# Moving the doubling of the keys' operand rows from VectorE to ScalarE, in pieces of four heads, and the identity's cast to an earlier place

## The chip, the cores and the metric

One Trainium2 chip, eight cores, each running the same program on its own data. The time is the device time of the slowest core in microseconds (us). Runs are compared by their median.

## The reference

One transformer layer on x of 2048 rows and 256 columns: causal attention with 16 heads of width 16, then a mixture of eight experts of which each row uses two.

```python
Q = (X @ Wq.T + bq).reshape(B, S, H, d_head) * scale     # X = layernorm(x)
K = (X @ Wk.T + bk).reshape(B, S, H, d_head) * scale
V = (X @ Wv.T + bv).reshape(B, S, H, d_head)
scores = where(causal, einsum('bqhd,bkhd->bhqk', Q, K), -inf)
x = x + einsum('bhqk,bkhd->bqhd', softmax(scores), V).reshape(B, S, D) @ Wo.T + bo
# h = layernorm(x); w, sel = top 2 of h @ Wr, softmax over the two
x = x + sum over e of gate[e] * (h @ We[e] + be[e])
```

Everything is float32 outside; the scores must be accurate to float32, which is why the kernel splits queries and keys into three bf16 parts.

## The kernel before, in words

Core i takes the query rows i, i+8, i+16, ... (256 rows, two blocks of 128) and all 2048 keys. No core talks to another. Keys and values for all 2048 rows are made on every core, in four chunks of 512 rows.

**Stage 1, projections** (up to about 63 us). For each chunk: VectorE takes moments and normalises (`moments`, `normalise`), TensorE transposes (`T`), ScalarE copies the transposed rows out of PSUM, TensorE multiplies by Wk (`K`) and Wv (`V`). A key tile is cut into three bf16 parts: ScalarE makes the high part ("cut", L695), VectorE the rest (L842), ScalarE the middle part ("mid", L703), GpSimd or, from chunk 1 on, VectorE the low part (L850). SP stores the parts to DRAM (L434) and gathers them back (L422) into the operand `Ko`, in which the six products of parts stand under each other as rows 0 to 95. Rows 0 to 31 are gathered as the pair (high, middle). Rows 32 to 63 are the same 32 rows again: instead of a third gather, VectorE copies them (`double`, L954), one instruction for eight heads. Rows 64 to 95 are gathered too. GpSimd puts ones in rows 96 to 98 (L1034), one memset for each chunk. ScalarE copies values out of PSUM into `Vg` (L684).

**Stage 2, row maxima.** The softmax needs a row's maximum. TensorE multiplies queries and keys (L521, item `M`, named by head group of four heads, query block of 32 and key chunk), and VectorE reduces each bank (L889, or L894 with the causal mask, which reads `tri`). There is a ring of three PSUM banks (`MB`) for this, so TensorE can be three items ahead of VectorE and no more. When all maxima of a head group are there, VectorE folds them (L856), GpSimd splits them in bf16 parts (L1007 to L1010), TensorE turns them with the bf16 identity `id_b` (L532, item `turn`), and ScalarE places them as three more rows of the query operand (L711). `id_b` is cast from `id_f` by VectorE (L974) just ahead of its first maximum.

**Stage 3, attention units.** There are 48 units, each one head group by 256 keys: sixteen for the first query block (four in each of four groups), then 32 for the second. A unit n has its scores (L618, eight matmuls into one of two PSUM tiles `ST`), exponentials on ScalarE (L741 for units at the causal edge, two instructions of shrinking width, L744 for whole ones, 1024 wide), on edge units a mask by GpSimd (L1016, L1017), and three units later its values (L639). The scores of unit n wait for the exponentials of unit n-2. Between them stand maxima of later groups, so stage 2 runs on inside stage 3. Units 0 to 15 are all edge units; unit 16 is the first whole one.

**Stage 4**, from about 110 us on, mixed with stage 3: output projection, second layernorm, gates and experts.

The order of all this is one list written by hand (`schedule`, `ORDER`). Every engine walks the same list and takes what is its own, so the place of an item sets its place in each queue. Engines wait for each other by semaphores. `double` increments `doubled` once for each copy; TensorE waits for it at the first maximum of a chunk and half of the heads (`FIRST_OF_KEYS`, L514 to L517). The four chunks' doublings stand: chunk 0 ahead of the keys of chunk 3, chunk 1 after the last near maxima, chunk 2 in unit 5, chunk 3 at the start of unit 10.

Of the kernel before, what the change touches and what calls it, by code (L numbers as in the profile page):

```python
# [126 lines left out]
    return [("mid", c, f) for f in range(FC)]  # L127


def values_of(c):  # L130
    return [("V", c, n) for n in range(TC // 2)]

# [7 lines left out]
def schedule():  # L140

    own, jobs = OWN_JOB, CHUNK_JOBS
    order = [("moments", jobs[0]), ("norm", jobs[0]), ("moments", own)] + transposes(0) + [("norm", own)] + keys(0)[:1]
    order += [("moments", jobs[1]), ("TQ",)] + keys(0)[1:] + cuts(0)[:1] + [("Q", 0), ("norm", jobs[1])] + cuts(0)[1:]
    order += middles(0)[:1] + [("Q", 1), ("cut", 0), ("cut", 1)] + middles(0)[1:] + values_of(0)[:1]
    order += [("mid", 0), ("mid", 1)] + transposes(1) + [("gather", 0), ("moments", jobs[2])] + values_of(0)[1:]
    order += keys(1)[:1] + [("gather queries",), ("moments", jobs[3]), ("norm", jobs[2])] + keys(1)[1:] + cuts(1)
    order += transposes(2) + middles(1) + values_of(1)[:1] + [("norm", jobs[3])] + keys(2) + cuts(2)  # L160
    order += transposes(3) + [("ones",), ("gather", 1)] + middles(2) + values_of(1)[1:] + [("double", 0)] + keys(3) + cuts(3)
    near = [m for g in range(NG) for m in maxima(0, g, range(0, 2))]
    far = [maxima(0, g, range(2, SB)) for g in range(NG)]
    first, second, third, fourth = values_of(2) + values_of(3)
    order += [first] + near[:3] + middles(3) + [("gather", 2), ("late",), ("gather", 3)] + near[3:6] + [second] + near[6:] + [("double", 1)]
    order += far[0][:2] + [third] + far[0][2:] + [fourth] + far[1][:2] + [("turn", 0, 0)] + far[1][2:]

    at = [[] for _ in range(NU)]
    at[1].append(("turn", 0, 1))
    for g, (start, end) in enumerate([(0, 2), (3, 5)]):  # L170
        spread(at, far[g + 2], start, end)
        at[end + 3].append(("turn", 0, g + 2))
    early = [[m for m in maxima(1, g) if m[3] < NC - 1] for g in range(NG)]
    late = [[m for m in maxima(1, g) if m[3] == NC - 1] for g in range(NG)]
    for g, (start, end) in enumerate([(6, 12), (13, 19), (20, 27), (28, 35)]):
        spread(at, early[g] + late[g], start, end)
        at[end + 2].append(("turn", 1, g))
    at[17].append(("xb",))
    at[5].append(("double", 2))
    at[10].insert(0, ("double", 3))  # L180
    for (qb, g), n in LAST_UNIT.items():
        if n + PV_LAG + 4 < NU:
            at[n + PV_LAG + 2].append(("D", qb, g))
            at[n + PV_LAG + 4].append(("B", qb, g))
    first = BLOCK_JOBS[0]
    for n, items in [(23, [("W3", 0), ("W", 0)]), (24, [("norm", first)]), (27, [("T2", 0)]), (29, [("L", 0)]),
                     (30, [("gexp", 0)]), (31, [("gate", 0)]), (34, [("GT", 0)])]:
        at[n] += items
    at[NU - 6].append(("E", 0, 0))
    for n in range(NU):  # L190
        order.append(("S", n))
        if n >= PV_LAG:
            order.append(("PV", n - PV_LAG))
        order += at[n]
    order += [("PV", NU - 3), ("E", 0, 1), ("PV", NU - 2), ("PV", NU - 1)]

    last = QB - 1
    own = [("E", last, e) for e in range(E)]
    order += [("E", 0, 2), ("D", last, NG - 1), ("E", 0, 3), ("B", last, NG - 1), ("W3", last), ("W", last)]
    order += [("norm", BLOCK_JOBS[last])] + [("E", 0, e) for e in range(4, E)] + [("T2", last), ("GB", 0)]  # L200
    order += [("L", last), ("gexp", last), ("gate", last)]
    order += own[:5] + [("GT", last)] + own[5:7] + [("GB", last)] + own[7:]
    return order
# [20 lines left out]
LAST_SUMS = [[i for i in ORDER if i[:2] in (("E", qb), ("GB", qb))][-1] for qb in range(QB)]  # L224
FOLDS = {maxima(qb, g)[-1]: (qb, g) for qb in range(QB) for g in range(NG)}
FIRST_M = [i for i in DVE_ITEMS if i[0] == "M"][0]
FIRST_OF_KEYS = {(c, f): [i for i in DVE_ITEMS if i[0] == "M" and i[3] == c and HG * i[1] // HF == f][0]
                 for c in range(NC) for f in range(FC)}


def build_program(nc, X, Xq, WqT, WkT, WvT, WoT, bq, bk, bv, bo, Wr, We, be, ident, sumsel, trimask, edgemask, out):
    ctx = ExitStack()
    with ctx:
# [227 lines left out]
        def _(pe):  # L461
# [45 lines left out]
            def result(item, bank):  # L507
                if item[0] == "M":
                    _, g, b, c = item
                    f = HG * g // HF  # L510
                    if item == FIRST_M:

                        pe.wait_ge(q_ops, 16 * TERMS)
                    if item == FIRST_OF_KEYS[c, f]:  # L514

                        pe.wait_ge(k_rest[c], 16 * len(K_REST))
                        pe.wait_ge(doubled, FC * c + f + 1)  # L517

                    w = min(CW, KB * (b + 1) - CW * c)
                    for j in range(HG):  # L520
# [139 lines left out]
        def _(act):  # L660
# [72 lines left out]
            def exps(n):  # L733
# [10 lines left out]
                    last = nc.scalar.activation(probs[:, n % P_SLOTS, :, :, :], ST[n % 2][:, :, :, :], ACT.Exp, scale=SCALE)  # L744
                last.then_inc(exp_done, 1)

            for item in ORDER:
                if item == ("norm", CHUNK_JOBS[0]):
                    normalise_half()
                elif item in COPIED:  # L750
                    copy_out(item)
                elif item[0] == "cut":
                    split_high(split_item(item))
                elif item[0] == "mid":
                    split_middle(split_item(item))
                elif item[0] == "S":
                    exps(item[1])
                elif item[0] == "PV":
                    for (qb, g), end in LAST_UNIT.items():
                        if end == item[1]:  # L760
                            read_sums(qb, g)
                elif item[0] == "turn":
                    place_maxima(item)
                elif item[0] == "T2":
                    read_turned(item[1])
                elif item[0] == "gexp":
                    gate_exp(item[1])
                elif item[0] == "GT":
                    read_gates(item[1])

        @block.vector
        def _(dve):
# [173 lines left out]
                    nc.vector.tensor_tensor(y[:, qb, :], bank[:, 0:F], y[:, qb, :], ALU.add).then_inc(read_dve, 1)  # L946
                    dve.wait_ge(read_dve, DVE_ITEMS.index(item) + 1)

            def double(c):

                dve.wait_ge(k_pair[c], 16 * len(K_PAIR))
                for f in range(FC):
                    heads = slice(HF * f, HF * (f + 1))
                    nc.vector.tensor_copy(Ko[PAIR:2 * PAIR, c, heads, :], Ko[0:PAIR, c, heads, :]).then_inc(doubled, 1)  # L954

            for item in ORDER:
                if item[0] == "double":
                    double(item[1])
                elif item[0] == "moments":
                    tiles, _, loaded = jobs[item[1]]  # L960
                    moments(item[1], tiles, loaded)
                elif item[0] == "norm":
                    tiles, outs, _ = jobs[item[1]]
# [6 lines left out]
                    low(split_item(item))  # L970
                elif item in DVE_ITEMS:
                    if item == FIRST_M:
                        dve.wait_ge(id_loaded, 16)
                        nc.vector.tensor_copy(id_b[:, :], id_f[:, :]).then_inc(consts_ready, 1)  # L974
                        dve.wait_ge(masks_loaded, 32)
                        dve.wait_ge(pool_consts, 1)
                    stream(item)
# [124 lines left out]
```

## Time and profile before

| | |
|---|---|
| median of 3 runs | 169.09 us (168.22 to 170.7) |
| profiled execution | 169.67 us; span of its slowest core (core 1) 167.6 us |
| spans of the cores | 161.8 to 167.6 us |
| mean granted TensorE clock | 0.868 (core 1) to 0.932 (core 5) |
| busy share, core 1: TensorE, VectorE, ScalarE, GpSimd | 87%, 69%, 42%, 44% |

The span is the time from the first to the last instruction of a core; the run's time has about two microseconds more around it. The busy shares are averages over stages with different limits. TensorE's busy time includes stretches at half of its clock, in which the same matmuls take twice as long, so a high share alone doesn't say that it has much to do.

### The profile page before, as it was taken

The numbers are of one execution on the slowest core, as the hardware profiler recorded it, in microseconds if no ns is written. First come the engines' busy times: TensorE is split into PE (matmuls) and PEld (weight loads), VectorE is DVE, ScalarE is ACT, GpSimd is POOL, SyncE is SP. The second block draws the span as 40 slices with busy tenths as digits, with TensorE's granted clock in tenths as the row PEclk, the third lists the DMA queues.
The fourth block names the chain that finished last, engine by engine and source line by source line (L and its number), as shares of the span: only waits on it lengthen the run. The fifth ranks groups of instructions, "written<-read, shape, count | busy, mean of one in ns | idle before, by whom it ended". The sixth has DMA issues, their size and how long they took to land.

```text
span 167.6 us, 4467 instructions; the slowest of 8 cores (161.8 to 167.6 us)
## 1 busy us (share of the span) xinstructions
PE 146.3 (87%) x1788; PEld 95.0 (57%) x1788; DVE 115.1 (69%) x305; ACT 69.8 (42%) x142; POOL 73.1 (44%) x129
## 2 busy tenths in 40 slices
PE   7979798997048697997998999999999999998993
PEld 2347646564024544663754666765765677867771
DVE  2658997789993747639487678889789611155892
ACT  3137457473111025361532417646655878500100
POOL 8414670399940013859473760371352190711000
PEclk9999999999956789555555559999999999999999
DMA  4598257976939898900000000000000000000000
GB/s 141 141 295 267 97 189 190 217 223 155 260 116 262 166 223 198 338 22 0 6 0 4 0 4 0 4 0 4 4 4 0 6 4 0 6 0 4 31 0 31
DMA packets 12628, 15.12 MB, mean 90 GB/s; under 512 B 2008, under 2 KB 11872, under 8 KB 12000
## 3 DMA queue, kind: packets, MB, share of 16 engines
q1 hardware_dynamic: 12608, 14.84, 33.2%
q8 instruction: 14, 0.23, 0.6%
q14 instruction: 6, 0.05, 0.1%
HBM read 11.03 MB, written 3.80 MB: 89 GB/s over the span
## 4 chain that ended last, share of the span: by engine, by line
PE 56%; DVE 23%; issue 8%; DMA 5%; ACT 3%; SPq 2%; POOL 2%; DVEq 0%; POOLq 0%
PE OB L639 12%; PE ST L618 10%; PE MB L521 9%; PE ST L573 7%; PE ST L503 5%; DMA x_sb<-in_X 5%; DVE Ko L954 5%; DVE pm L889 4%; DVE st L790 3%; PE ST L494 2%; PE MB L545 2%; DVE x_sb L820 2%; DVE rest L842 2%; PE OB L573 2%; PE MB L540 2%
## 5 line engine op out<-in xcount | busy, mean ns | idle before, releaser
L521 PE MATMUL MB<-Ko,Qo 96*32 96x512 bf16 (+1 forms) x320 | 32.1, 441 | 11.5 <-DVE pm L894 7.3
L889 DVE TENSOR_REDUCE pm<-MB 128x1 f32<-128x512 f32 x48 | 31.5, 686 | 13.4 <-PE MB L521 13.1
L741 ACT ACTIVATE x_sb<-ST 128x512 f32<-128x512 f32 (+3 forms) x64 | 22.7, 409 | 25.3 <-PE ST L618 24.7
L618 PEld LDWEIGHTS ST<-Qo,Ko 99*128 99x128 bf16 x384 | 22.5, 109 | 11.9 <-issue 6.9
L639 PE MATMUL OB<-x_sb,Vg 128*32 128x128 f32 (+7 forms) x768 | 28.2, 274 | 0.0
L618 PE MATMUL ST<-Qo,Ko 99*128 99x128 bf16 (+7 forms) x384 | 27.6, 219 | 0.0
L1016 POOL TENSOR_SCALAR x_sb<-x_sb 128x128 f32<-128x128 f32 x32 | 18.6, 580 | 16.2 <-ACT x_sb L741 16.2
L894 DVE CUSTOM_DVE_ANT_0 junk<-MB,tri 128x256 bf16<-128x256 f32 (+1 forms) x32 | 17.9, 656 | 7.7 <-PE MB L521 7.7
L744 ACT ACTIVATE x_sb<-ST 128x1024 f32<-128x1024 f32 x16 | 16.2, 1024 | 10.3 <-PE ST L618 10.3
L639 PEld LDWEIGHTS OB<-x_sb,Vg 128*32 128x32 f32 x768 | 17.7, 122 | 4.2 <-issue 1.0
L521 PEld LDWEIGHTS MB<-Ko,Qo 96*32 96x32 bf16 x320 | 9.3, 107 | 17.2 <-DVE pm L894 7.9
L1034 POOL MEMSET Ko<- 3x4096 f32 x4 | 16.0, 3992 | 6.7 <-DVE x_sb L820 6.5
L503 PE MATMUL ST<-wv,xT 128*128 128x256 f32 x64 | 18.7, 444 | 0.0
L1007 POOL CAST mparts<-mr 128x4 bf16<-128x4 f32 x8 | 2.6, 323 | 34.3 <-DVE mr L856 34.3
L503 PEld LDWEIGHTS ST<-wv,xT 128*128 128x128 f32 x64 | 13.6, 221 | 3.7 <-issue 1.6
L1017 POOL TENSOR_TENSOR x_sb<-x_sb,edge 128x128 f32<-128x128 f32 x32 | 14.6, 455 | 2.7
L954 DVE COPY Ko<-Ko 32x4096 bf16<-32x4096 bf16 x8 | 15.6, 1983 | 0.1
L494 PE MATMUL ST<-xT,wk 128*128 128x512 f32 x32 | 14.7, 597 | 0.8 <-ACT xT L684 0.8
L991 POOL TENSOR_TENSOR rs<-ve,neg_half 128x4 f32<-128x4 f32 (+2 forms) x7 | 5.9, 842 | 16.5 <-DVE ve L795 16.4
L573 PE MATMUL ST<-xT 128*128 128x256 f32 x48 | 12.0, 387 | 0.0
L684 ACT ACTIVATE Vg<-ST 128x512 f32<-128x512 f32 x8 | 4.8, 596 | 15.5 <-PE ST L503 15.5
L494 PEld LDWEIGHTS ST<-xT,wk 128*128 128x128 f32 x32 | 5.8, 190 | 6.8 <-issue 6.3
(100 smaller groups left out, 173.1 us busy)
## 6 DMA issues: line engine op xcount, KB each, us to landing
Ko<-k_parts SPq DMA_DIRECT2D x16, 256.0 KB, 5.2
k_parts<-parts_k SPq DMA_DIRECT2D x8, 384.0 KB, 4.6
xT<-in_We SPq DMA_DIRECT2D x8, 256.0 KB, 5.2
x_sb<-in_X SPq DMA_DIRECT2D x3, 512.0 KB, 8.3
Qo<-q_parts SPq DMA_DIRECT2D x6, 128.0 KB, 5.8
x_sb<-in_X SPq DMA_DIRECT2D x2, 256.0 KB, 2.9
q_parts<-parts_q SPq DMA_DIRECT2D x2, 192.0 KB, 2.7
xq<-in_Xq SPq DMA_DIRECT2D x1, 256.0 KB, 5.1
```

The costliest lines, as they stand in the source:

```text
L494: last = nc.tensor.matmul(bank, wk[:, a, P * f:P * (f + 1)], xT[:, a, CW * c:CW * (c + 1)], start=(a == 0), stop=(a == FC - 1))
L503: last = nc.tensor.matmul(bank[:, D * t:D * (t + 1)], xT[:, a, row:row + P], wv[:, a, :], start=(a == 0), stop=(a == FC - 1))
L521: last = nc.tensor.matmul(bank[BQ * j:BQ * (j + 1), 0:w], Qo[0:SR, (HG * g + j) % HF, f, BQ * b:BQ * (b + 1)], Ko[0:SR, c, HG * g + j, 0:w ...
L573: last = nc.tensor.matmul(bank[:, 0:F], xT2[:, qb, a, :], we_sb[:, a, F * e:F * (e + 1)], start=(a == 0), stop=(a == FC - 1))
L618: last = nc.tensor.matmul(ST[n % 2][:, k, j, 0:P - q0], Ko[0:SX, (kt + k) // TC, h, row:row + P], Qo[0:SX, h % HF, h // HF, P * qb + q0:P ...
L639: last = nc.tensor.matmul(OB[VW * j:VW * (j + 1), q0:P], Vg[:, kt + k, slot_of(g, j), :], probs[:, n % P_SLOTS, k, j, 0:P - q0], start=(kt ...
L741: last = nc.scalar.activation(probs[:, n % P_SLOTS, k, :, 0:w], ST[n % 2][:, k, :, 0:w], ACT.Exp, scale=SCALE)
L744: last = nc.scalar.activation(probs[:, n % P_SLOTS, :, :, :], ST[n % 2][:, :, :, :], ACT.Exp, scale=SCALE)
L889: nc.vector.tensor_reduce(first, bank[:, 0:w], AX.X, ALU.max).then_inc(read_dve, 1)
L894: nc.vector.tensor_tensor_reduce(out=junk[:, k % M_RING, 0:w], in0=bank[:, 0:w], in1=tri[:, CW - w:CW], scale=1.0, scalar=NEG, op0=ALU.add ...
L954: nc.vector.tensor_copy(Ko[PAIR:2 * PAIR, c, heads, :], Ko[0:PAIR, c, heads, :]).then_inc(doubled, 1)
L1016: link(nc.gpsimd.tensor_scalar(block_, block_, BIG, None, ALU.min))
```

## The change

VectorE's `double` is taken out. ScalarE gets a `double` that copies rows 0 to 31 of `Ko` to rows 32 to 63 for four heads instead of eight, so there are sixteen copies of 2048 elements a row where there were eight of 4096. The items stand at new places in the order: chunk 0's four pieces around the keys and cuts of chunk 3, chunk 1's around the value projections of chunks 2 and 3, chunk 2's one at the end of each of the units 2 to 5, chunk 3's one at the start of each of the units 8 to 11. TensorE waits for a head group's piece rather than for a half. The cast of the identity moves ahead of the moments of chunk 2.

```diff
+def doubles(c):
+    return [("double", c, g) for g in range(NG)]
...
-    order += ... + values_of(1)[1:] + [("double", 0)] + keys(3) + cuts(3)
+    order += ... + values_of(1)[1:] + keys(3)[:1] + doubles(0)[:2] + keys(3)[1:]
+    order += cuts(3)[:1] + doubles(0)[2:3] + cuts(3)[1:] + doubles(0)[3:]
...
-    order += [first] + near[:3] + middles(3) + [("gather", 2), ("late",), ("gather", 3)] + near[3:6] + [second] + near[6:] + [("double", 1)]
-    order += far[0][:2] + [third] + far[0][2:] + [fourth] + far[1][:2] + [("turn", 0, 0)] + far[1][2:]
+    order += [first] + near[:3] + middles(3) + [("gather", 2), ("late",), ("gather", 3)] + near[3:6] + [second] + near[6:] + doubles(1)[:1]
+    order += far[0][:2] + [third] + doubles(1)[1:3] + far[0][2:] + [fourth] + doubles(1)[3:] + far[1][:2] + [("turn", 0, 0)]
+    order += far[1][2:]
...
-    at[5].append(("double", 2))
-    at[10].insert(0, ("double", 3))
+    for g in range(NG):
+        at[2 + g].append(("double", 2, g))
+        at[8 + g].insert(0, ("double", 3, g))
...
-                    if item == FIRST_OF_KEYS[c, f]:
+                    if item == FIRST_OF_KEYS[c, g]:
                         pe.wait_ge(k_rest[c], 16 * len(K_REST))
-                        pe.wait_ge(doubled, FC * c + f + 1)
+                        pe.wait_ge(doubled, NG * c + g + 1)
...
+            def double(c, part):            # on ScalarE
+                if part == 0:
+                    act.wait_ge(k_pair[c], 16 * len(K_PAIR))
+                heads = slice(HG * part, HG * (part + 1))
+                nc.scalar.activation(Ko[PAIR:2 * PAIR, c, heads, :], Ko[0:PAIR, c, heads, :], ACT.Copy).then_inc(doubled, 1)
...
-            def double(c):                  # on VectorE
-                dve.wait_ge(k_pair[c], 16 * len(K_PAIR))
-                for f in range(FC):
-                    heads = slice(HF * f, HF * (f + 1))
-                    nc.vector.tensor_copy(Ko[PAIR:2 * PAIR, c, heads, :], Ko[0:PAIR, c, heads, :]).then_inc(doubled, 1)
...
+                    if item[1] == CHUNK_JOBS[2]:
+                        dve.wait_ge(id_loaded, 16)
+                        nc.vector.tensor_copy(id_b[:, :], id_f[:, :]).then_inc(consts_ready, 1)
                     moments(item[1], tiles, loaded)
...
                     if item == FIRST_M:
-                        dve.wait_ge(id_loaded, 16)
-                        nc.vector.tensor_copy(id_b[:, :], id_f[:, :]).then_inc(consts_ready, 1)
                         dve.wait_ge(masks_loaded, 32)
```

## Rows read from the trace of the kernel before

**Rows 1.** Page, part 2, 40 equal slices: the granted TensorE clock in tenths.

```profile
PEclk9999999999956789555555559999999999999999
```

**Rows 2.** Cores: span and mean granted clock.

```profile
core 0: 163.6 us, clock 0.922
core 1: 167.6 us, clock 0.868
```

**Rows 3.** Windows, core 1: busy us (count) per engine, granted clock, DMA share, GB/s.

```profile
63.80:94.30 30.50, 27.97 (x406) 16.85 (x402) 20.61 (x46) 12.41 (x34) 19.23 (x42) 0.54 0.27 74
```

**Rows 4.** Timeline of VectorE, core 1: start, us, what, [idle before].

```profile
36.14 8.42 DVE L954 COPY Ko<-Ko 32x4096 bf16<-32x4096 bf16 x2
44.60 1.41 DVE L842 SCALAR_TENSOR_TENSOR rest<-ST,bqk,parts_k 128x512 f32<-128x512 f32 x2
45.92 2.18 DVE L974 CAST id_b<-id_f 128x128 bf16<-128x128 f32 x1
...
75.45 2.35 DVE L954 COPY Ko<-Ko 32x4096 bf16<-32x4096 bf16 x2
```

**Rows 5.** Timeline of TensorE, core 1, 38 to 60 us.

```profile
38.44 1.89 PE L503 MATMUL ST<-wv,xT 128*128 128x256 f32 x8
...
48.19 1.26 PE L521 MATMUL MB<-Ko,Qo 96*32 96x512 bf16 x12 [7.31 <-DVE pm L894]
49.38 3.67 PE L503 MATMUL ST<-wv,xT 128*128 128x256 f32 x8
...
55.99 3.59 PE L503 MATMUL ST<-wv,xT 128*128 128x256 f32 x8
```

**Rows 6.** Timeline of GpSimd, core 1, 30 to 50 us.

```profile
31.88 16.14 POOL L1034 MEMSET Ko<- 3x4096 f32 x4 [6.51 <-DVE x_sb L820]
```

**Rows 7.** Lines by form, ScalarE, core 1: xcount, busy us, mean ns.

```profile
L744 ACT ACTIVATE x_sb<-ST 128x1024 f32<-128x1024 f32 x16 | 16.2, 1024 | 10.3 <-PE ST L618 10.3
...
L703 ACT ACTIVATE parts_k<-rest 128x512 bf16<-128x512 f32 x8 | 4.8, 633 | 6.6 <-DVE rest L842 6.6
...
L703 ACT ACTIVATE parts_q<-rest 128x256 bf16<-128x256 f32 x2 | 0.7, 408 | 0.0
```

**Rows 8.** Timeline of ScalarE, core 1, 33 to 101 us.

```profile
35.21 0.60 ACT L684 ACTIVATE Vg<-ST 128x512 f32<-128x512 f32 x1
...
63.23 0.59 ACT L711 ACTIVATE Qo<-MB 3x512 bf16<-3x512 f32 x1 [0.51 <-PE MB L532]
...
93.49 0.82 ACT L741 ACTIVATE x_sb<-ST 128x384 f32<-128x384 f32 x2 [1.48 <-PE ST L618]
...
100.62 1.02 ACT L744 ACTIVATE x_sb<-ST 128x1024 f32<-128x1024 f32 x1 [2.39 <-PE ST L618]
```

**Rows 9.** Timeline of ScalarE, core 5, 85 to 96 us.

```profile
89.32 0.82 ACT L741 ACTIVATE x_sb<-ST 128x384 f32<-128x384 f32 x2 [1.48 <-PE ST L618]
...
94.89 1.02 ACT L744 ACTIVATE x_sb<-ST 128x1024 f32<-128x1024 f32 x1 [1.14 <-PE ST L618]
```

**Rows 10.** Timeline of ScalarE, core 0, 36 to 98 us.

```profile
37.46 0.60 ACT L684 ACTIVATE Vg<-ST 128x512 f32<-128x512 f32 x1
...
96.70 1.02 ACT L744 ACTIVATE x_sb<-ST 128x1024 f32<-128x1024 f32 x1 [1.14 <-PE ST L618]
```

**Rows 11.** Timeline of VectorE, core 1, 17 to 22 us.

```profile
19.88 1.39 DVE L790 BATCH_NORM_STATS2 st<-x_sb 128x6 f32<-128x256 f32 x4
```

**Rows 12.** Timeline of GpSimd, core 1, 17 to 22 us.

```profile
19.91 1.16 POOL L998 TENSOR_TENSOR parts_k<-rest,parts_k 128x512 bf16<-128x512 f32 x1 [1.55 <-ACT parts_k L703]
```

**Rows 13.** Timeline of TensorE, core 5, 85 to 96 us.

```profile
90.61 0.56 PE L618 MATMUL ST<-Qo,Ko 99*128 99x64 bf16 x8
...
94.23 0.62 PE L618 MATMUL ST<-Qo,Ko 99*128 99x128 bf16 x8
```

**Rows 14.** Timeline of TensorE, core 1, 90 to 101 us.

```profile
94.77 0.56 PE L618 MATMUL ST<-Qo,Ko 99*128 99x64 bf16 x8
...
99.55 1.03 PE L618 MATMUL ST<-Qo,Ko 99*128 99x128 bf16 x8
```

More of the change, by code:

```diff
@@ L160, in schedule @@
     order += transposes(2) + middles(1) + values_of(1)[:1] + [("norm", jobs[3])] + keys(2) + cuts(2)
-    order += transposes(3) + [("ones",), ("gather", 1)] + middles(2) + values_of(1)[1:] + [("double", 0)] + keys(3) + cuts(3)
+    order += transposes(3) + [("ones",), ("gather", 1)] + middles(2) + values_of(1)[1:] + keys(3)[:1] + doubles(0)[:2] + keys(3)[1:]
+    order += cuts(3)[:1] + doubles(0)[2:3] + cuts(3)[1:] + doubles(0)[3:]
     near = [m for g in range(NG) for m in maxima(0, g, range(0, 2))]
@@ L226 @@
 FIRST_M = [i for i in DVE_ITEMS if i[0] == "M"][0]
-FIRST_OF_KEYS = {(c, f): [i for i in DVE_ITEMS if i[0] == "M" and i[3] == c and HG * i[1] // HF == f][0]
-                 for c in range(NC) for f in range(FC)}
+FIRST_OF_KEYS = {(c, g): [i for i in DVE_ITEMS if i[0] == "M" and i[3] == c and i[1] == g][0]
+                 for c in range(NC) for g in range(NG)}
 def build_program(nc, X, Xq, WqT, WkT, WvT, WoT, bq, bk, bv, bo, Wr, We, be, ident, sumsel, trimask, edgemask, out):
@@ L749, in _ @@
                     normalise_half()
+                elif item[0] == "double":
+                    double(item[1], item[2])
                 elif item in COPIED:
@@ L947, in stream @@
                     dve.wait_ge(read_dve, DVE_ITEMS.index(item) + 1)
-            def double(c):
-                dve.wait_ge(k_pair[c], 16 * len(K_PAIR))
-                for f in range(FC):
-                    heads = slice(HF * f, HF * (f + 1))
-                    nc.vector.tensor_copy(Ko[PAIR:2 * PAIR, c, heads, :], Ko[0:PAIR, c, heads, :]).then_inc(doubled, 1)
             for item in ORDER:
-                if item[0] == "double":
-                    double(item[1])
-                elif item[0] == "moments":
+                if item[0] == "moments":
                     tiles, _, loaded = jobs[item[1]]
+                    if item[1] == CHUNK_JOBS[2]:
+                        dve.wait_ge(id_loaded, 16)
+                        nc.vector.tensor_copy(id_b[:, :], id_f[:, :]).then_inc(consts_ready, 1)
                     moments(item[1], tiles, loaded)
```

## The prediction

> **What bounds the kernel now.** I read four views of the profile in this order: the spans and clocks of all cores, the granted clock along the span, the chain of waits between 36 and 49 us, and the timelines of each engine around it.
>
> The kernel is finished when its slowest core is: core 1 here, 167.6 us, four more than core 0 [rows 2]. The clock row shows where cores differ: each digit is 4.19 us; it is high in the projections, at half in the slice from 46 us, comes back, is at half again from 67 us on core 1, and is full from about 100 us on [rows 1]. From unit 16 of the attention (the first one with a whole 1024-wide exponential) every core needs the same time: core 1 starts that exponential at 100.62 and ends at 167.6, core 0 starts it at 96.70 and ends at 163.6 [rows 2, 8, 10], 67.0 and 66.9 us. So the question is one alone: when does the latest core reach unit 16? The change touches nothing behind it.
>
> Ahead of it there are two stretches that matter. The first is a hole in TensorE's work of 7.31 us that ends at 48.19 [rows 5]. VectorE makes it: its two copies of key rows for chunk 0 take 8.42 us, the two rests of chunk 3 another 1.41, and the cast of the identity 2.18 before the first maximum is read out of its bank [rows 4]. The same copies take 2.35 us for two later on. The difference is GpSimd, which clears its rows of the same tile from 31.88 to 48.02 in four memsets [rows 6]; the cast ends when the last memset does. After the hole TensorE is at the lower level (1.2 GHz): the eight value matmuls of 1.89 us take 3.67 and 3.59 [rows 5]. By the Trainium skill (SBUF — State Buffer, its reading of the port diagram) a VectorE instruction in a two-port mode and a GpSimd instruction lock each other out for a whole instruction while ScalarE has ports of its own; the trace agrees. ScalarE is not touched by the memsets in the trace: a value copy at 35.21, inside them, takes its usual 0.60 us [rows 8].
>
> The second stretch is units 0 to 13, edge units, 63.8 to 94.3 us on core 1: TensorE 27.97 of 30.50 us busy, VectorE 20.61, ScalarE only 12.41, mean granted clock 0.54 [rows 3]. Two pairs of copies on VectorE lie in it, the first at 75.45 for 2.35 us [rows 4].
>
> **The change part by part.** *One ScalarE copy.* 32 rows of 2048 bf16 elements. No such form is in the trace. Nearest are the other copies: 256 elements take 408 ns and 512 take 633 [rows 7], 0.88 ns an element, so 2048 cost 0.633 + 1536 x 0.88 = 1.98 us; the 1024-wide exponential has 1024 ns [rows 7], twice that 2.05. Instructions that follow each other overlap a little, so I take 1.9. Bounds: 1.02, if packed bf16 went at double rate, and four times 633 ns, 2.53. Sixteen are 30 us of ScalarE in place of the 15.6 us that VectorE spends on eight (8.42 + three pairs of about 2.4). Page figures (the Trainium skill, ScalarE: Activation LUTs, "What ACT_TABLE_LOAD costs") would make it 0.186 + 2048 x 0.833 ns = 1.89 us, an estimate that would leave the sum where it is.
>
> *Chunk 0, 35 to 50 us.* Clock of core 1. ScalarE ends its value copy at 35.8 [rows 8]. Then in its queue: two copies to 39.6, the high part 0.69 to 40.3, a copy to 42.2, high part to 42.9, a copy to 44.8, a value copy 0.6 to 45.4, the two middles 1.3 to 46.7. (0.6 and 0.7 are what a 512-wide ScalarE operation takes [rows 7, 8].) VectorE, now free, makes the second rest at 42.9 to 43.6 and reads the three waiting maxima at about 0.4 to 0.7 each, to 45.0, where it started them behind a cast that ended at 48.1 [rows 4]. TensorE fills the next three banks meanwhile and starts the third pair of value projections at about 45.4 instead of 49.38 [rows 5]: 4.0 us earlier. Behind the waiting ScalarE stand the middles, then VectorE's lows, SP's stores and its gathers of chunks 2 and 3 and the late weights; the middles end at 46.7, about where they did, and the lows no longer stand behind the cast, so all of SP's queue is about a microsecond earlier. The memsets lose their two blockers and end by 48 at the latest, wanted only at unit 0.
>
> *Chunk 1, 50 to 62 us.* The hole is 3 to 4 us long instead of 7.3 and the clock row already has its half level from 46 us [rows 1], so I take the low price: value projection 3.6, to 49.1. ScalarE: copy 0.6, chunk 1's first piece 1.9, to 51.6; TensorE's maximum that needs it and the next value projection start at 51.9 instead of 55.99 [rows 5]. It ends at 55.5 at the low clock or 53.8 at the full one. Now ScalarE is the chain: value copy 0.6, two pieces 3.8, value copy 0.6, the last piece 1.9, and only then the first placing of maxima: 55.5 + 6.9 = 62.4, or 60.7. It was at 63.23 [rows 8]. Of four microseconds 0.8 to 2.5 are left; I take 61.5.
>
> *Units 0 to 13.* ScalarE's 12.41 us of work [rows 3] grow by eight pieces to 12.4 + 15.2 = 27.6 us, in strict order: a unit's scores wait for the exponential two units before. With 1 us of waits and the placing itself (0.6) unit 13's exponentials end at 61.5 + 0.6 + 27.6 + 1.0 = 90.7. Before they ended at 93.49 + 0.82 = 94.3 on core 1 and 90.1 on core 5 [rows 8, 9]. So ScalarE becomes the bound in here and it makes a core with a good clock slightly slower and core 1 faster. VectorE's 4.8 us of copies are gone and were the cause of TensorE's waits for free banks. Scores of unit 14 start when unit 12's exponentials end, 89.9. From there to unit 16's scores it is 94.23 - 90.61 = 3.6 us at a good clock [rows 13] or 99.55 - 94.77 = 4.8 at the low one [rows 14], and 0.7 to 1.1 us more to its exponential [rows 9, 14, 8]: 94.2 to 95.8. I take 95.0.
>
> *The slowest core.* Core 0 runs 37.46 - 35.21 = 2.25 us behind core 1 at the start of this [rows 8, 10] (its inputs land later), and a chain on ScalarE keeps that: 97.25. Plus 66.9 is 164.1.
>
> *The cast.* It moves ahead of chunk 2's moments, where VectorE starts at 19.88 and GpSimd at 19.91 a blocking 1.16 us [rows 11, 12]. VectorE is first by 0.03 us: price 0.2 us. If it comes second, 1.2 to 2.2 us (2.18 was its blocked time [rows 4]), on the path, because this is where TensorE waits for normalised rows. The gain from having it away from 45.9 is in the chunk 0 term. The finer waits (four heads) add no instruction of note on TensorE; without them the maxima of the second group would wait as they do now.
>
> **The sum.** 164.1 + 0.2 = 164.3, and outside the span lie 169.67 - 167.6 = 2.1 us: 166.4, or 3.3 less than the profiled execution, which itself is 0.6 above the median of the runs shown. I predict a median of 166.2 us (-1.7%). About 2% is what a measurement can tell from no change: 165.7 and 172.5 are the borders.
>
> **The rivals.**
> *The clock stays up* (0.25). If the shorter hole keeps TensorE at 2.4 GHz, both value projections take 1.89, unit 0 comes 2.7 us earlier still, and the last lap 0.8 less: 162.7. For it: in the rows the clock is still full when the hole opens, and the new hole is half as long. Against: 3 us of it stay.
> *The low clock lasts* (0.18). With ScalarE as bound, TensorE's work from unit 2 to 13 is thinned out; if it is then at the low level for three more units past 16, each pays three stretches of 1.03 - 0.62 = 0.41 us [rows 13, 14]: 3 x 1.2 = 3.7, 170.
> *The copy is dearer, and slower results* (0.09). Fifteen pieces lie on the chain (three, four, eight above). Each 0.1 us on a piece is 1.5 us at the end: at 2.09 us a piece nothing is won, at 2.32 the kernel is 2% slower, and at 2.53 it takes 166.2 + 15 x 0.63 = 175.7. The rows put it under that. A page speaks the same way: the Trainium skill (ScalarE: Activation LUTs, "Rules for kernel authors") wants plain arithmetic on VectorE, up to three times faster in bf16.
> *The change opens nothing* (0.08): the maxima in chunk 0 wait for something else (a gather not landed, the cast blocked at 19.9 by 2 us), and the time stays at 168 to 170.
> My own forecast has 0.40 and a range of its own of 164.8 to 168.2.
>
> **How the numbers follow.** Faster: 0.25 from the clock rival and a third of the forecast, 0.38. Slower: the dear copy and the tail of the lasting clock, 0.11. The same: 0.51. The range takes in most of the clock rival below and of the lasting clock above: 163.0 to 170.8.
>
> **What would show it.** Copies at 1.9 us on ScalarE and none on VectorE; first maxima read at about 44 us, not 46 to 48; the third value pair near 45.4; the first placing at 60.7 to 62.4; ScalarE nearly unbroken from there to unit 13, its idle time ended by TensorE only in units 6 to 8; unit 16 at 95 on a typical core and 97 on the latest; 66.9 us behind it. It is wrong if the piece costs over 2.1 us, if TensorE is still the bound of units 2 to 13, or if the clock differs behind unit 16.

## The result and the profile after

The changed kernel takes 177.86 us (median of four runs, 176.22 to 187.04) against 169.43 for the kernel before: ratio 1.047, 95% interval 1.031 to 1.063. It is slower by 4.7%, where 1.7% faster was forecast. The profiled execution took 176.22 us, its slowest core 174.4. In some executions of any of these kernels the cores of one die run at a lower clock and the time is some per cent longer; the ratios that stand with an interval leave such executions out.

Page of the changed kernel, core 1: TensorE's row of part 1 (busy us, share, instructions), and the clock row of part 2, 40 slices of 4.36 us.

```profile
PE 151.6 (87%) x1788; PEld 97.8 (56%) x1788; DVE 100.1 (57%) x297; ACT 99.9 (57%) x158; POOL 67.5 (39%) x129
...
PEclk9999999999555895755555555599999999999999
```

TensorE is busy five microseconds longer with the same 1788 matmuls, so part of the loss is clock: the last stretch at the half level goes from the slice at 74 us to the one that ends at 113, where it went from 67 to 100 before [rows 1].

I cut every core's span at two instructions that the prediction used: the first placing of maxima, and the exponential of unit 16. The start of the first cut is the second value copy of chunk 1 (35.21 us on core 1 before), so that late inputs don't count. Medians over the eight cores, with the range:

| | value copy to first placing | placing to unit 16 | unit 16 to the end |
|---|---|---|---|
| before | 27.8 (26.7 to 28.1) | 33.6 (31.4 to 37.4) | 66.9 (66.9 to 67.4) |
| changed | 26.4 (26.0 to 27.9) | 40.1 (39.7 to 40.8) | 68.4 (67.0 to 71.1) |

The first part gains 1.4 us and the units lose 6.5. The end falls in two groups, which its median hides: 67.0 to 67.1 us on four cores, 69.7 to 71.1 on the other four, among them the slowest. The first 12 us behind unit 16's exponential tell why, on core 1 (71.0) and then on core 3 (67.1), as windows (per engine busy us and count, in the order TensorE, its weight loads, VectorE, ScalarE, GpSimd; then granted clock, DMA share, GB/s):

```profile
103.36:115.36 12.00, 12.00 (x182) 7.79 (x183) 6.70 (x16) 5.58 (x8) 1.12 (x5) 0.62 0.01 1
101.88:113.88 12.00, 12.00 (x259) 8.16 (x259) 10.84 (x29) 7.70 (x14) 5.00 (x13) 1.00 0.01 3
```

TensorE has no idle time in either, but its clock is 0.62 in one and 1.00 in the other. All four cores with the long end have 0.61 to 0.74 there, all four with the short one 0.99 or 1.00. So the loss behind unit 16 is one of clock.

ScalarE of the changed kernel, core 1, timeline (start, length, what, [idle before, what ended it]):

```profile
35.82 3.71 ACT L759 ACTIVATE Ko<-Ko 32x2048 bf16<-32x2048 bf16 x2
...
61.20 1.91 ACT L759 ACTIVATE Ko<-Ko 32x2048 bf16<-32x2048 bf16 x1
63.14 0.59 ACT L718 ACTIVATE Qo<-MB 3x512 bf16<-3x512 f32 x1
...
73.17 1.91 ACT L759 ACTIVATE Ko<-Ko 32x2048 bf16<-32x2048 bf16 x1
75.11 0.82 ACT L748 ACTIVATE x_sb<-ST 128x384 f32<-128x384 f32 x2
75.95 0.59 ACT L718 ACTIVATE Qo<-MB 3x512 bf16<-3x512 f32 x1
76.66 1.91 ACT L759 ACTIVATE Ko<-Ko 32x2048 bf16<-32x2048 bf16 x1
78.59 0.61 ACT L748 ACTIVATE x_sb<-ST 128x256 f32<-128x256 f32 x2
79.08 0.29 ACT L738 ACTIVATE O_sb<-OB 128x128 f32<-128x128 f32 x1
...
82.13 1.03 ACT L748 ACTIVATE x_sb<-ST 128x512 f32<-128x512 f32 x2 [2.48 <-PE ST L625]
...
85.12 0.59 ACT L718 ACTIVATE Qo<-MB 3x512 bf16<-3x512 f32 x1
87.00 0.82 ACT L748 ACTIVATE x_sb<-ST 128x384 f32<-128x384 f32 x2 [1.28 <-PE ST L625]
...
103.36 1.02 ACT L751 ACTIVATE x_sb<-ST 128x1024 f32<-128x1024 f32 x1 [2.39 <-PE ST L625]
```

Every piece (L759) takes 1.91 us. From 67 to 79 us ScalarE never rests, and the placing (L718) and the reading of sums (L738) stand in the same queue behind pieces. Then it stands idle for 2.48 and 1.28 us, waiting for TensorE's scores. TensorE on the same core:

```profile
45.58 3.78 PE L510 MATMUL ST<-wv,xT 128*128 128x256 f32 x8
...
52.41 3.78 PE L510 MATMUL ST<-wv,xT 128*128 128x256 f32 x8
...
63.83 0.59 PE L625 MATMUL ST<-Qo,Ko 99*128 99x128 bf16 x8 [2.52 <-ACTq L721]
...
76.59 0.62 PE L528 MATMUL MB<-Ko,Qo 96*32 96x512 bf16 x4 [2.53 <-ACT Qo L718]
...
79.51 1.03 PE L646 MATMUL OB<-x_sb,Vg 128*32 128x128 f32 x16 [1.99 <-ACT O_sb L738]
...
85.77 0.59 PE L547 MATMUL MB<-sel,O_sb 128*128 128x4 f32 x2 [1.65 <-ACT Qo L718]
```

The third pair of value projections starts at 45.58, as forecast, instead of 49.38 [rows 5]; at the low clock, as forecast. But TensorE then stands four times for ScalarE, where in the kernel before it had no such wait from 55 to 105 us: 2.52 us at unit 0 for the first placing, 2.53 before a maximum (L528), 1.99 before values (L646) and 1.65 before a sum (L547). None of them is a wait for exponentials. A `turn` takes one of the three banks of the maxima, and that bank is free again only when ScalarE has placed it; a group's first values wait until ScalarE has read the sums of the group before. TensorE works in order, so the scores of the next unit stand behind such a wait, and that is what ScalarE is idle for afterwards. The two engines wait in turn.

The stretch of [rows 3] and the one at the low clock, core 1, as windows:

```profile
63.80:94.30 30.50, 23.88 (x364) 14.94 (x368) 13.42 (x31) 25.30 (x37) 13.17 (x32) 0.57 0.22 66
75.00:112.00 37.00, 31.71 (x428) 19.81 (x432) 17.82 (x42) 23.08 (x39) 13.35 (x31) 0.50 0.01 2
```

Beside [rows 3], ScalarE has gone from 12.41 to 25.30 us of 30.50 and VectorE from 20.61 to 13.42, and TensorE from 27.97 to 23.88: less was done in the same time. The second row is 37 us at the lower level (1.2 GHz) throughout, with TensorE busy for 31.7 of them.

The cast at its new place cost what was forecast, first VectorE's and then GpSimd's row:

```profile
19.82 0.21 DVE L970 CAST id_b<-id_f 128x128 bf16<-128x128 f32 x1
19.96 1.39 DVE L806 BATCH_NORM_STATS2 st<-x_sb 128x6 f32<-128x256 f32 x4
```

```profile
19.86 1.19 POOL L1006 TENSOR_TENSOR parts_k<-rest,parts_k 128x512 bf16<-128x512 f32 x1 [1.55 <-ACT parts_k L710]
```

It begins 0.04 us ahead of GpSimd and takes 0.21.

### The profile page after: what moved, and what is told of

It is laid out like the page before. It is cut to its first block, busy times and chain, and to the rows that moved or that the text cites. A ratio compares the mean times of both kernels' runs of the same rounds, so it can differ in the third digit from the quotient of the medians.

```text
span 174.4 us, 4483 instructions; the slowest of 8 cores (168.1 to 174.4 us)
## 1 busy us (share of the span) xinstructions
PE 151.6 (87%) x1788; PEld 97.8 (56%) x1788; DVE 100.1 (57%) x297; ACT 99.9 (57%) x158; POOL 67.5 (39%) x129
## 4 chain that ended last, share of the span: by engine, by line
PE 53%; ACT 20%; DVE 12%; issue 6%; DMA 5%; SPq 2%; POOL 1%; DVEq 0%; ACTq 0%
PE OB L646 11%; ACT Ko L759 11%; PE ST L625 10%; PE MB L528 8%; PE ST L580 6%; PE ST L510 5%; DMA x_sb<-in_X 5%; ACT x_sb L748 4%; DVE st L806 3%; PE MB L552 3%; DVE pm L905 2%; ACT Qo L718 2%; PE ST L501 2%; PE MB L547 2%; DVE x_sb L836 2%
## 5 line engine op out<-in xcount | busy, mean ns | idle before, releaser
L905 DVE TENSOR_REDUCE pm<-MB 128x1 f32<-128x512 f32 x48 | 31.6, 686 | 24.7 <-PE MB L528 24.4
L528 PE MATMUL MB<-Ko,Qo 96*32 96x512 bf16 (+1 forms) x320 | 34.1, 470 | 8.4 <-DVE pm L910 3.2
L625 PEld LDWEIGHTS ST<-Qo,Ko 99*128 99x128 bf16 x384 | 23.5, 111 | 15.7 <-issue 7.4
L625 PE MATMUL ST<-Qo,Ko 99*128 99x128 bf16 (+7 forms) x384 | 28.7, 224 | 2.9 <-ACTq L721 2.5
L646 PE MATMUL OB<-x_sb,Vg 128*32 128x128 f32 (+7 forms) x768 | 28.9, 279 | 2.0 <-ACT O_sb L738 2.0
L759 ACT ACTIVATE Ko<-Ko 32x2048 bf16<-32x2048 bf16 x16 | 30.3, 1908 | 0.4
L1024 POOL TENSOR_SCALAR x_sb<-x_sb 128x128 f32<-128x128 f32 x32 | 16.8, 524 | 25.9 <-ACT x_sb L748 25.9
L646 PEld LDWEIGHTS OB<-x_sb,Vg 128*32 128x32 f32 x768 | 18.2, 124 | 6.5 <-issue 3.7
L510 PE MATMUL ST<-wv,xT 128*128 128x256 f32 x64 | 19.4, 456 | 0.0
L528 PEld LDWEIGHTS MB<-Ko,Qo 96*32 96x32 bf16 x320 | 9.8, 113 | 14.0 <-DVE pm L910 5.2
L1042 POOL MEMSET Ko<- 3x4096 f32 x4 | 14.0, 3507 | 6.7 <-DVE x_sb L836 6.5
L1015 POOL CAST mparts<-mr 128x4 bf16<-128x4 f32 x8 | 1.5, 192 | 37.1 <-DVE mr L872 37.1
L858 DVE SCALAR_TENSOR_TENSOR rest<-ST,bqk,parts_k 128x512 f32<-128x512 f32 x8 | 5.9, 745 | 6.9 <-ACT parts_k L702 6.9
(100 smaller groups left out, 169.0 us busy)
```

The source lines that it names most:

```text
L510: last = nc.tensor.matmul(bank[:, D * t:D * (t + 1)], xT[:, a, row:row + P], wv[:, a, :], start=(a == 0), stop=(a == FC - 1))
L528: last = nc.tensor.matmul(bank[BQ * j:BQ * (j + 1), 0:w], Qo[0:SR, (HG * g + j) % HF, f, BQ * b:BQ * (b + 1)], Ko[0:SR, c, HG * g + j, 0:w ...
L625: last = nc.tensor.matmul(ST[n % 2][:, k, j, 0:P - q0], Ko[0:SX, (kt + k) // TC, h, row:row + P], Qo[0:SX, h % HF, h // HF, P * qb + q0:P ...
L646: last = nc.tensor.matmul(OB[VW * j:VW * (j + 1), q0:P], Vg[:, kt + k, slot_of(g, j), :], probs[:, n % P_SLOTS, k, j, 0:P - q0], start=(kt ...
L759: nc.scalar.activation(Ko[PAIR:2 * PAIR, c, heads, :], Ko[0:PAIR, c, heads, :], ACT.Copy).then_inc(doubled, 1)
L905: nc.vector.tensor_reduce(first, bank[:, 0:w], AX.X, ALU.max).then_inc(read_dve, 1)
```

## The experiments

They were run in four groups, e1 to e4, e5 to e8, e9 to e12 and e13 to e15, each on a chip of its own and beside runs of the kernel before on that chip (medians 170.0, 169.8, 169.3 and 170.3 us). The time is the median of all four or five runs, and the ratio is to the before of the same group. The readings rest mostly on the stages: the same cuts as above, medians over the cores of one profiled execution. A median of cores is not the slowest core, which sets the time. From the placing to unit 16 the cores took 31.4 to 37.4 us in the kernel before, 25.8 to 31.5 in e7, 25.7 to 29.7 in e13, and the slowest core was in each at the upper end.

| | edit | us | ratio | to placing | placing to 16 | end |
|---|---|---|---|---|---|---|
| | before | 169.4 | | 27.8 | 33.6 | 66.9 |
| | changed | 177.9 | 1.047 | 26.4 | 40.1 | 68.4 |
| e1 | cast alone | 172.3 | 1.013 | 25.6 | 35.8 | 67.4 |
| e15 | cast alone, again | 170.2 | 1.000 | 26.2 | 34.8 | 67.0 |
| e2 | chunk 0 on ScalarE, cast | 165.9 | 0.976 | 24.1 | 33.8 | 66.9 |
| e8 | e2 without the cast's move | 173.4 | 0.998 (0.987 to 1.009) | 25.8 | 33.6 | 66.9 |
| e3 | chunks 0, 1 on ScalarE, cast | 171.1 | 1.011 (1.000 to 1.022) | 27.0 | 36.2 | 67.2 |
| e10 | e3, placing ahead of the piece | 175.2 | 1.034 | 24.5 | 35.3 | 67.2 |
| e5 | e3 and fillers | 168.9 | 0.995 | 27.1 | 32.9 | 67.3 |
| e4 | chunks 2, 3 on ScalarE alone | 178.9 | 1.052 | 28.0 | 39.8 | 67.6 |
| e9 | changed and fillers | 176.5 | 1.042 | 26.5 | 39.3 | 67.5 |
| e6 | e2, late pieces spread, ScalarE | 163.6 | 0.968 (0.960 to 0.976) | 24.2 | 31.9 | 68.3 |
| e11 | e6 and fillers | 164.7 | 0.984 (0.970 to 0.997) | 23.5 | 31.4 | 68.3 |
| e7 | e2, late pieces spread, VectorE | 164.0 | 0.966 | 23.4 | 27.3 | 69.9 |
| e12 | e7 and fillers | 163.4 | 0.964 (0.955 to 0.974) | 24.0 | 27.4 | 69.9 |
| e13 | spread, first three VectorE, then ScalarE | 161.4 | 0.948 | 24.0 | 26.1 | 68.3 |
| e14 | e13 and fillers | 160.9 | 0.949 (0.919 to 0.978) | 24.7 | 27.4 | 68.4 |

Ratios without an interval are medians of all runs divided, and stand for no more than that. e10's is of no use: its profiled execution took 166.67 us and the other three 174 to 178.

**The change in its parts (e1 to e4).** My theory after the result: chunk 0's pieces bring all the gain, the pieces in the units all the loss. The rival: the pieces of the first part leave the clock low.

The cast alone, against the kernel before:

```diff
+                    if item[1] == CHUNK_JOBS[2]:
+                        dve.wait_ge(id_loaded, 16)
+                        nc.vector.tensor_copy(id_b[:, :], id_f[:, :]).then_inc(consts_ready, 1)
                     moments(item[1], tiles, loaded)
...
                     if item == FIRST_M:
-                        dve.wait_ge(id_loaded, 16)
-                        nc.vector.tensor_copy(id_b[:, :], id_f[:, :]).then_inc(consts_ready, 1)
```

> The kernel before with only the identity's cast moved ahead of chunk 2's moments; all copies stay on VectorE. My theory: VectorE's hole ahead of the first maxima loses the 2.2 us of the blocked cast, the first placing of maxima comes 1.5 to 2 us earlier than in the kernel before, units 2 to 13 and the tail are untouched: ratio 0.985 to 0.995. Rival (the cast is what costs at its new place, blocked by GpSimd for 1.2 to 2.2 us where TensorE waits for normalised rows): ratio 1.00 to 1.015.

Its runs spread from 168.4 to 178.4. The first placing came 2.2 us earlier, but units 0 to 16 took 2.2 us longer: nothing was won.

Chunk 0 alone (ON_ACT is the set of chunks that ScalarE copies in pieces; the others are copied by VectorE in two instructions at their old places); the cast stays at its early place:

```diff
+ON_ACT = (0,)
```

> The changed kernel with only chunk 0's four pieces on ScalarE; chunks 1 to 3 are copied by VectorE in two instructions at their old places. My theory (all the loss comes from ScalarE pieces in units 2 to 11, all the gain from chunk 0): third value projections at 45.5 as in the changed kernel, first placing at 59.5 to 60.5, units 0 to 13 as long as before (27 us), tail 66.9: 166 us, ratio 0.975 to 0.985. Rival (the loss comes from the first part, ScalarE's pieces there leaving the clock low): no faster than the kernel before, ratio 1.00 to 1.02.

165.91 us, 2.4% under the kernel before: the theory's number. The placing comes 3.7 us earlier, and the units take what they took. But two things are changed here, the pieces and the cast; e8 below parts them.

```diff
-ON_ACT = (0,)
+ON_ACT = (0, 1)
```

> As the last one, with chunk 1's four pieces on ScalarE too and chunks 2 and 3 on VectorE. My theory: first placing 1.3 us earlier than in the kernel before as in the changed kernel (so 2 us of the gain of chunk 0 alone are lost again to the four pieces between the value copies), units 0 to 13 in 27 us, tail 66.9: ratio 0.985 to 1.00. Rival (chunk 1's pieces start the loss): ratio over 1.01.

171.08: both were partly right. The placing was 2.9 us later than in e2, and the units took 36.2 us, which the theory had at 33.6. So chunk 1's pieces have a price beyond their time. TensorE's waits of this kernel, 55 to 105 us (us in total, times, longest), and its clock row:

```profile
PE ST L635 <- ACTq L731: 3.3, 1, 3.3
```

```profile
PEclk9996999999957995555555559999999999999999
```

It waits 3.3 us at unit 0 for the first placing, which stands behind the last piece. The clock is at half from the slice at 63 us to the one that ends at 101; e5 asks whether the wait did that. Then chunks 2 and 3 alone, with the cast back at its old place:

```diff
-ON_ACT = (0,)
+ON_ACT = (2, 3)
```

> The kernel before with only chunks 2 and 3 as four ScalarE pieces each, in units 2 to 5 and 8 to 11; chunks 0 and 1 and the cast as before. My theory: first placing as before, from unit 0 to unit 14 some 32.5 us in place of 27, and on some cores a tail of 71 in place of 66.9: ratio 1.045 to 1.065, the whole loss of the change and more. Rival (pieces in the units cost little, and the low clock comes from the first part): ratio 1.00 to 1.02.

178.86 us, ratio 1.052: the whole loss of the change, with the first part as before. TensorE's waits of its slowest core in the same window:

```profile
PE MB L549 <- POOL mparts L1036: 2.9, 3, 1.6
PE MB L557 <- ACT Qo L728: 2.2, 1, 2.2
...
PE OB L656 <- ACT O_sb L748: 2.0, 1, 2.0
PE MB L538 <- ACT Qo L728: 1.5, 1, 1.5
```

The waits for ScalarE are the same three as in the changed kernel: placing, sums, placing. The longest entry is another, for GpSimd's parts of the maxima: 2.9 us, where the kernel before has 1.3.

**Is it ScalarE's work or its queue? (e6, e7)** Chunk 2's keys are wanted by the maxima of one head group at a time, from unit 7 on; chunk 3's from unit 12 on. The pieces can be spread:

```diff
-    for g in range(NG):
-        at[2 + g].append(("double", 2, g))
-        at[8 + g].insert(0, ("double", 3, g))
+    for (c, g), n in {(2, 0): 5, (3, 0): 10, (2, 1): 12, (3, 1): 16, (2, 2): 19, (3, 2): 22, (2, 3): 26, (3, 3): 30}.items():
+        at[n].append(("double", c, g))
```

> Chunk 0 on ScalarE, chunk 1 on VectorE, and chunks 2 and 3 in eight ScalarE pieces again, but each only as early as its head group needs it: units 5, 10, 12, 16, 19, 22, 26 and 30. ScalarE has as many pieces in the attention as in the changed kernel. Theory A (ScalarE's queue was overfull in units 2 to 11, so that placings and sums, for whose banks TensorE waits, came 1.6 to 2.5 us late): these waits go, at most 0.5 us is left for each piece, 166 to 168 us. Theory B (any ScalarE piece in the attention delays the chain by its 1.9 us): eight times 1.9, 178 us or more.

163.59 us: 3.2% faster than before, two to four microseconds better than expected, with as many ScalarE pieces in the attention as in the changed kernel. The rival that each piece costs its own 1.9 us falls. But only three of the eight now lie ahead of unit 16, so ScalarE has both less work in that stretch and its pieces further apart; no run has all eight there and the placings ahead of them, and which of the two counts more stays open. What is left of the waits for ScalarE (slowest core, same window):

```profile
PE OB L652 <- ACT O_sb L744: 2.8, 2, 2.2
...
PE MB L558 <- ACT Qo L724: 1.1, 1, 1.1
```

3.9 us in place of 9.1 in the changed kernel (2.52 + 2.53 + 1.99 + 1.65 and 0.4 for an exponential). The same places on VectorE:

```diff
+            def double_piece(c, g):         # on VectorE
...
+                heads = slice(HG * g, HG * (g + 1))
+                nc.vector.tensor_copy(Ko[PAIR:2 * PAIR, c, heads, :], Ko[0:PAIR, c, heads, :]).then_inc(doubled[c], 1)
```

> The same with the eight late pieces on VectorE, 0.6 us each instead of two times 2.4 us in one place. If TensorE's wait for VectorE at the two double copies (up to 2.0 us in the kernel with chunk 0 alone on ScalarE) is worth what it looks, 1 to 3 us less than that kernel: 163 to 165 us. If TensorE's low clock is the bound there and covers it, 165.5 to 166.

164.03 us. The units fall to 27.3 us in the median of the cores, six less than before. TensorE's waits of the slowest core, same window ("issue" is time for which the profile shows no cause):

```profile
PE MB L534 <- issue: 1.2, 1, 1.2
PE MB L545 <- POOL mparts L1042: 1.1, 1, 1.1
PE MB L534 <- DVE pm L911: 0.8, 2, 0.5
PE OB L652 <- ACT O_sb L744: 0.4, 1, 0.4
```

For VectorE's reading of maxima it waits 0.8 us, where e2's slowest core has:

```profile
PE MB L538 <- DVE pm L915: 4.2, 4, 2.0
```

But the end is 69.9 us, 3.0 more than before, for five pieces of 0.6 us. Behind unit 16 VectorE is the fuller engine: in the kernel before it is busy for 10.9 of the first 12 us there, ScalarE for 7.7 (core 5). ScalarE's pieces cost 1.4 us there (68.3).

**The clock (e5, e9, e11, e12).** Ten matmuls of zeros into the free score bank while TensorE waits for the first placing:

```diff
+                if n == 0:
+                    pe.wait_ge(ones_placed, NC)
...
+                    for _ in range(FILLERS):
+                        nc.tensor.matmul(ring4[0], zeros[:, 0:P], zeros[:, :], start=True, stop=True)
                 if kt == 0:
                     pe.wait_ge(max_placed, TURNS.index(("turn", qb, g)) + 1)
-                if n == 0:
-                    pe.wait_ge(ones_placed, NC)
...
```

> The last but one kernel (chunks 0 and 1 on ScalarE, 171.1 us) with ten matmuls of zeros, 128x512, ahead of unit 0, into its free score bank, while TensorE stands and waits for the first placing (3.3 us there). Theory A (that wait leaves TensorE's clock at the lower level in the units behind it, 36.2 us from the first placing to unit 16's exponential in place of 33.6): the clock stays up to about 75 us and unit 16 comes 2 to 3 us earlier, 168 us. Theory B (the low clock there has another cause): same time as without the fillers, 171 us, or 0.5 more.

Placing to unit 16 fell from 36.2 to 32.9 us on all cores alike (31.9 to 32.9). No work was taken out, and the placing comes when it came (27.1 and 27.0 us); what changed is that TensorE works through its wait, and the clock behind it. Its row of the slowest core:

```profile
PEclk9985899999987699999555559999999999999999
```

It is full from 58 to 79 us, where e3 is at half from 63 on. So a wait of 3 us ahead of unit 0 costs another 3 us behind it.

> The changed kernel itself with the ten filler matmuls ahead of unit 0. From its first placing to unit 16's exponential it needs 40.1 us, 6.5 more than the kernel before. If the clock at unit 0 is the larger cause, these fall to 36 or 37 as the fillers did with chunks 0 and 1 alone (36.2 to 32.9), 173 us. If the full ScalarE queue is the larger cause, its waits between units 6 and 9 drop the clock anyway: 38 to 39.5 us, 175 to 177 us.

39.3 in place of 40.1 us: in the changed kernel itself the fillers save 0.8 us of units, and the clock is lost anyway in the waits of units 6 to 9. The clock row of its slowest core, each digit 4.36 us:

```profile
PEclk9999999999667899965559855599999999999999
```

The queue is the larger cause in the units; 5.7 of the 6.5 us stay. At the end the fillers do more: one core alone still needs 71.3 us, with a granted clock of 0.60 in the first 12 us behind unit 16, and the other seven need 66.9 to 67.6, with 0.94 to 1.00. As the slowest core sets the time, the median of the runs shows little of it; one of the four took 173.1 us.

> Spread pieces on ScalarE (163.6 us) and the fillers. If TensorE's wait ahead of unit 0 (under a microsecond here) still matters for the clock: 162 to 163 us. If not, the fillers add up to 1 us: 164 to 164.6.

No gain: 164.67 beside 163.59.

> Spread pieces on VectorE (164.0 us) and the fillers, run to see it beside the last one: the same two outcomes, 162.5 to 163.5 or 164.5 to 165 us.

163.40, within the noise of e7; but here the clock is full on every core but one from 60 us on, as the slowest core's row has it:

```profile
PEclk9995999999985559999999999999999999999999
```

**The placing behind a piece (e10).**

```diff
-    order += ... + doubles(1)[3:] + far[1][:2] + [("turn", 0, 0)]
+    order += ... + far[1][:2] + [("turn", 0, 0)] + doubles(1)[3:]
```

> Chunks 0 and 1 on ScalarE (171.1 us), with the first placing taken ahead of chunk 1's last piece instead of behind it. Theory (a placing that stands behind a piece is the cost of chunk 1's pieces): the placing comes 1.9 us earlier, TensorE's wait ahead of unit 0 shrinks from 3.3 to 1.4 us, the clock stays up as with the fillers: 167 to 168.5 us. Rival (ScalarE's total work in that stretch counts, not the order): the 1.9 us come back in units 0 to 2, 170.5 to 171.5 us.

The runs scatter too much for the time to say anything, so the stages of the profiled execution must do. The placing came 2.5 us earlier, and the wait at unit 0 shrank from 3.3 us:

```profile
PE ST L635 <- ACTq L731: 1.4, 1, 1.4
```

Units 0 to 16 took 35.3 us, 0.9 less. The order explains the wait; that the clock stays up with it, as I had expected, was not seen.

**The cast's place (e8, e15).** e8 is e2 with the cast back ahead of the first maximum, so it has chunk 0's pieces alone.

> Chunk 0 on ScalarE and the rest on VectorE as in the kernel of 165.9 us, but the identity's cast at its old place ahead of the first maximum. My theory: it is blocked until the memset then running ends at about 45.9, so the maxima are read 2 us later and the time is 1 to 2 us longer, 167 to 168. Rival (the cast's place is worth nothing once the copies are gone): 166.

The placing is 1.7 us later than in e2. Two of its runs took 168.8 and 169.0 us and two 178 and 179, where three of e2's took 165.6 to 166.0; its ratio is 0.998 (0.987 to 1.009), no gain over the kernel before. VectorE of the slowest core:

```profile
44.35 0.75 DVE L868 SCALAR_TENSOR_TENSOR rest<-ST,bqk,parts_k 128x512 f32<-128x512 f32 x1 [1.89 <-ACT parts_k L712]
45.02 2.57 DVE L1000 CAST id_b<-id_f 128x128 bf16<-128x128 f32 x1
```

The cast takes 2.57 us beside GpSimd's memsets and 0.21 at its early place.

> The cast alone once more, since the first measurement of it spread over ten microseconds. Theory: first placing 2.2 us earlier than before, of which units 0 to 13 at the low clock give back about 2: 168 to 170 us, ratio 0.99 to 1.00. Rival: a loss, ratio over 1.01.

170.21 beside 170.28. So the cast alone is worth nothing that these runs can tell (e15), chunk 0's pieces alone are worth nothing either (e8), and the two together 2.4% (e2). My theory that the pieces bring all the gain was wrong. The hole ahead of the first maxima, 7.31 us in the kernel before [rows 5], shows the two as partners. TensorE on the slowest cores of e15, e8 and e2:

```profile
50.19 1.57 PE L538 MATMUL MB<-Ko,Qo 96*32 96x512 bf16 x12 [5.52 <-DVE pm L920]
```

```profile
47.67 1.26 PE L538 MATMUL MB<-Ko,Qo 96*32 96x512 bf16 x12 [5.37 <-DVE pm L920]
```

```profile
43.44 1.57 PE L538 MATMUL MB<-Ko,Qo 96*32 96x512 bf16 x12 [3.21 <-DVE pm L920]
```

Each alone takes about 2 us out of the hole, both together 4. Why 2 us less do not show in the time is not known; the placing is 1.6 and 2.0 us earlier in e15 and e8.

**The best of it (e13, e14).** The pieces of units 5, 10 and 12 on VectorE, those of units 16 to 30 on ScalarE, each with a semaphore of its own:

```diff
+LATE = [(3, 1), (2, 2), (3, 2), (2, 3), (3, 3)]          # these on ScalarE
...
+        piece_done = {(c, g): sem(f"piece{c}{g}") for c in (2, 3) for g in range(NG)}
```

> Spread pieces by engine: the three of units 5, 10 and 12 on VectorE, the five of units 16 to 30 on ScalarE. Theory (each engine's pieces cost where that engine is the fuller one): edge units as with VectorE's pieces, 27 to 28 us from the first placing to unit 16, and a tail as with ScalarE's pieces or a little under, 68.0 to 68.4 in place of 69.9: 162 to 163 us. Rival (the tail's price is that of the maxima's later wait for a piece, whoever copies it): tail 69 or more, 163.5 to 164.5.

161.39 us, 5% under the kernel before (170.28). The end is 68.3, as with ScalarE's pieces, and the units 26.1: the price of a piece goes by how full its engine is in that stretch.

> The same with the ten fillers ahead of unit 0. If the fillers keep the clock up on all cores, as in the kernel with VectorE's pieces: 160.5 to 162 us. If unit 0 is only later for them: 162.5 to 164.

160.89 us, ratio 0.949 (0.919 to 0.978): not to be told from e13.

## Why the prediction was wrong, step by step

- *The copy at 1.9 us*: right, 1.91 and 1.908 in the mean, also beside the memsets.
- *Chunk 0*: right to 0.2 us (45.58 for 45.4), low clock included. ScalarE's pieces took 1.91 us inside the memsets, and VectorE's copies there 4.2 each in the kernel before. By the Trainium skill (SBUF — State Buffer, "Who interferes with whom") ScalarE never waits for another engine's port; these traces agree.
- *Chunk 1*: 52.41 for 51.9, and the first placing at 63.14 on core 1, where 60.7 to 62.4 stood and 61.5 was taken. The 62.4 already had the value projection at the low clock, and that is how it ran, at 3.78 us for 3.6; with its start 0.5 us late this makes the 0.7 us over the upper bound. I did not say that TensorE would stand 2.5 us for that placing, though its own bank and projections were done.
- *Units 0 to 13*: this is the step that failed, at the term "1 us of waits". ScalarE's work was right (27.6 us forecast, 28.3 found, which is the 33.9 from the placing to the end of unit 13 less the placing itself and 5.0 of idle time), but unit 13 ended at 97.06 for 90.7. Of these 6.4 us 4.0 are that term, which measured 5.0 and not 1.0; 1.6 are the late placing and 0.7 ScalarE's work. The sum took ScalarE as an engine that always has work and TensorE as waiting only for exponentials. I had named what stood behind ScalarE in the projections, and not in the units: placings, on which a bank of the maxima hangs, and sums. e4 has this loss alone, and e6 is without it with the same pieces spread, three of them in these units.
- *The last lap and the end*: 103.36 for 95.0, and an end of 71.0 for 66.9. That every core needs the same time from unit 16 on was wrong on half of the cores: no item of the change stands there, but the clock was still low (0.61 to 0.74 in the first 12 us). The prediction names this as a sign of being wrong. The rival for it priced 3.7 us, and 2.8 to 4.2 came on these four, but on top of the lost units and not in their place.
- *The slowest core*: forecast as the late starter, core 0. In the profiled execution it was core 1 again.
- *The cast*: right, 0.21 us for 0.2, first by 0.04 us.
- *The rivals*: the slower one had the copy's price as its only lever (2.32 us a piece). The slower outcome came at 1.91. The rival of the low clock reached 170 us. Its 0.11 was too low because the mechanism with the most instructions behind it, the queue, was in no rival. ScalarE's share alone told of it: 27.6 us of work in a stretch that took core 5 before 26.7, from its placing to the end of unit 13's exponentials.

What stays open: the gain of the first part in e1 went into longer units in both runs of it, and I saw no wait that explains that; whether less of ScalarE's work in units 0 to 13 or its other order freed TensorE in e6; and why the clock came back ahead of unit 16 on some cores and behind it on others, which a single core of e1, e2, e5 and e9 shows too.

## What to carry to other kernels

Before moving work to an engine that looks idle, list what already stands in that engine's queue in each stretch and who waits for it, buffers that are freed as well as results; an engine that is filled to the length of the stretch delays all of them, and the engine that waits in order then starves it in return. Spread the work by when each part is wanted, and give each part to the engine with room at that moment: bunched on ScalarE, eight pieces cost 9 us (e4); spread over the units they were 2 us cheaper than VectorE's four copies (e6 beside e2), and 4.5 us with each on the engine that had room (e13). Where two delays stand one behind the other, test each alone and both together: the copies that another engine's memset blocked were worth moving only with the cast that the same memset blocked (e8, e15 and e2).

## What the runs showed of the hardware that was not expected

A TensorE wait of 3.3 us cost as much again behind it: zeros multiplied in that wait brought units 0 to 16 from 36.2 to 32.9 us. A cast of 128 by 128 elements takes 0.21 us or 2.57, by whether GpSimd's memset runs. An edit that brought the first placing 1.6 to 2.2 us forward (e1, e15) gained nothing by itself, nor did one of 2.0 us (e8), while both together gained 2.4% (e2). The same TensorE work behind unit 16, 12.00 of 12 us busy either way, went at a clock of 0.62 on one core and 1.00 on another of the same execution, and cost the first 4 us.
